# Cross-attention block: attention outputs re-laid through memory, row maxima turned on VectorE

## The edit

- A unit's raw output (`o_raw`, 128 x 256) is stored to memory. After four units, eight loads gather it as numerators and denominators (`od`), rows ordered by head dimension and then head. V's operand has eight columns of ones instead of one, so that every output row finds its denominator. VectorE inverts all denominators at once, 128 x 256, and GpSimd multiplies. The projection uses the rows of Wo in that order (`w_o2`). TensorE's output transposes (`turn_o`, `turn_back`) and their evictions are gone.
- The maxima are transposed by VectorE, after the first chunk of the following unit, into a 128 x 32 tile whose four 32-row groups are stored one by one. `mx_neg` is widened to 32 columns. TensorE's `turn_max` and ScalarE's `take_max` are gone.
- GpSimd's four passes over K for the batch element after the next are made in two of the four units, two passes each, and K's parts are stored one unit sooner.
- The queue on SyncE sends the maxima after the first half of the unit's operand rows, and the second half behind them.
- The projection moves from the first unit of the next batch element to its third; the last batch element's is put among the feed-forward's batches.

```diff
-    MX_STEP, O_STEP, OT_STEP, Y_STEP = 3, 4, 8, 11
+    INV_STEP, Y_STEP = 3, 9
...
             def load_max(u):
...
-                sp.dma_start(mx_scr[par], mx_bf[:, par, :, :]).then_inc(mx_stored, 16)
-                sp.wait_ge(mx_stored, 16 * (u + 1))
+                for a in range(P // 32):
+                    sp.dma_start(mx_scr[par, :, :, 32 * a:32 * a + 32], mx_bf[32 * a:32 * a + HG * QT, par, :, :]).then_inc(mx_stored, 16)
+                sp.wait_ge(mx_stored, 64 * (u + 1))
...
+            def store_o(u):
+                sp.wait_ge(o_done, u + 1 + 4)
+                if u % G == 0 and u >= 2 * G:
+                    sp.wait_ge(od_loaded, 16 * HD * (u // G - 1))
+                sp.dma_start(o_scr[u // G % 2, u % G], o_raw[:, u % 2, :]).then_inc(o_stored[u % 2], 16)
+            def load_o(n_):
+                for p in range(2):
+                    sp.wait_ge(o_stored[p], 16 * G // 2 * n_)
+                sp.wait_ge(oT_ready, n_)
+                heads = o_scr[(n_ - 1) % 2].rearrange("g (h n r) s -> (g h) n r s", h=HG, n=4)
+                for d in range(HD):
+                    sp.dma_start(od[NH * d:NH * (d + 1), :, :], heads[:, 0:2, d, :]).then_inc(od_loaded, 16)
...
             for u in range(G * B):
...
-                    sp.wait_ge(o_done, G * i + g + 1)
+                    store_o(u - 1)
                     if g == 0:
                         sp.wait_ge(k_stored, 48 * (i + 1))
-                    load_unit(i, g)
+                    load_unit(i, g, (0,))
...
+                if 0 < u <= G * (B - 1):
+                    load_unit(i, g, (1,))
+                if u > G and u % G == 1:
+                    load_o(u // G)
...
-                if u % G == 0 and 0 < u // G < B - 1:
-                    store_k(u // G + 1)
-                    if u // G + 2 < B:
-                        load_k(u // G + 2)
+                if u % G == G - 1 and u // G + 2 < B:
+                    store_k(u // G + 2)
+                if u % G == 0 and 0 < u // G < B - 2:
+                    load_k(u // G + 2)
...
-                link(nc.gpsimd.memset(v_op[:, lo:hi, :, :, HD:HD + 1], 1.0))
+                link(nc.gpsimd.memset(v_op[:, lo:hi, :, :, HD:2 * HD], 1.0))
...
-            def normalise(u, slot):
-                turned = o_t.rearrange("p (t j r) -> p t j r", t=QT, j=HG)
-                pool.wait_ge(o_ev, u + 1)
-                link(nc.gpsimd.tensor_tensor(o_inv[:, :, :], turned[:, :, :, HD], one_neg[:, :, :], ALU.pow))
...
+            def normalise(n_):
+                pool.wait_ge(o_inv_ready, n_)
+                pool.wait_ge(y_ps, n_)
+                nc.gpsimd.tensor_tensor(oT, o_num, o_den, ALU.mult).then_inc(oT_ready, 1)
...
-                if i + 2 < B:
-                    split_k(i + 2, g)
+                if i + 2 < B and g in (1, 2):
+                    split_k(i + 2, 2 * g - 2)
+                    split_k(i + 2, 2 * g - 1)
...
+            def turn_max(u):
+                dve.wait_ge(mx_ready, u + 1)
+                if u > 1:
+                    dve.wait_ge(mx_split, 4 * (u - 1))
+                nc.vector.transpose(mx_t[:, u % 2, :], mx_neg[:, u % 2, :]).then_inc(mx_ev, 1)
...
+                if c == 0 and pos:
+                    turn_max(G * i + g - 1)
...
+            def invert(n_):
+                dve.wait_ge(od_loaded, 16 * HD * n_)
+                nc.vector.reciprocal(o_den, o_den).then_inc(o_inv_ready, 1)
...
+                    if g == 2 and t == INV_STEP and i:
+                        invert(i)
...
-            def turn_max(u, par, bank_):
-                pe.wait_ge(mx_ready, u + 1)
-                nc.tensor.transpose(bank(bank_)[0:HG * QT, 0:P], mx_neg[:, par, :], ident[:, :]).then_inc(mxT_ps, 1)
...
-            def turn_o(u, par, bank_):
-                pe.wait_ge(o_done, u + 4)
-                for t in range(QT):
-                    m = nc.tensor.transpose(bank(bank_)[:, t * P:(t + 1) * P], o_raw[:, par, t * P:(t + 1) * P], ident[:, :])
-                m.then_inc(o_turned, 1)
...
             def feed_forward():
-                turn_o(B * G, 1, PV_BANK)
                 widen(1)
-                turn_back(B, PV_BANK)
-                turn_x(2)
-                narrow(0)
-                project_o(B, PV_BANK)
-                widen(2)
-                for b in range(1, B - 3):
+                for b in range(0, B - 3):
                     turn_x(b + 2)
                     narrow(b)
+                    if b == 2:
+                        project_o(B, PV_BANK)
                     widen(b + 2)
```

More of the change, by code:

```diff
@@ L96, in flamingo_block @@
             ORDER += [("s", g_, t_ + 2, 0), ("s", g_, t_ + 2, 1)]
[L97 to L103, removed]
+            if g_ == 2 and t_ == Y_STEP:
                 ORDER.append(("y",))
@@ L168, in flamingo_block @@
         half_neg = sb("half_neg", [P, B * QT], fp32)
-        one_neg = sb("one_neg", [P, QT, HG], fp32)
         ln_sum = sb("ln_sum", [P, B * QT], fp32)
@@ L174, in flamingo_block @@
         mx_part = sb("mx_part", [P, 2, 2, PR, QT, RANGES], fp32)
-        mx_neg = sb("mx_neg", [P, 2, HG * QT], fp32)
-        mx_t = sb("mx_t", [HG * QT, 2, P], fp32)
-        mx_bf = sb("mx_bf", [HG * QT, 2, PARTS, P], bf16)
+        mx_neg = sb("mx_neg", [P, 2, 32], fp32)
+        mx_t = sb("mx_t", [P, 2, 32], fp32)
+        mx_bf = sb("mx_bf", [P, 2, PARTS, 32], bf16)
         q_first = sb("q_first", [P, 2, PARTS, BANK], bf16)
@@ L219, in flamingo_block @@
         w0 = 0
-        oT = work[:, w0:w0 + S]
+        od = sb("od", [P, 2, S], fp32)
+        o_num, o_den = od[:, 0, :], od[:, 1, :]
+        w_o2 = work[:, w0:w0 + D]
         w0 = w0 + S
@@ L234, in flamingo_block @@
         o_raw = work[:, o_rest:o_rest + 2 * S].rearrange("p (b s) -> p b s", b=2)
-        o_q = work[:, o_rest + 2 * S:o_rest + 2 * S + QT * D].rearrange("p (t d) -> p t d", t=QT)
+        oT = work[:, o_rest + 2 * S:o_rest + 3 * S]
         blT_pj = sb("blT_pj", [RANK, D], fp32)
-        o_inv = sb("o_inv", [P, QT, HG], fp32)
         inv_s = sb("inv_s", [P, 4], fp32)
@@ L250, in flamingo_block @@
         m0_scr = nc.dram_tensor("m0_scr", [PARTS, KEYS], bf16, kind="Internal").ap()
+        o_scr = nc.dram_tensor("o_scr", [2, G, P, S], fp32, kind="Internal").ap()
         v_scr = nc.dram_tensor("v_scr", [B, P, KT, D], fp32, kind="Internal").ap()
@@ L325, in flamingo_block @@
         mx_split = sem("mx_split")
-        mxT_ps = sem("mxT_ps")
         mx_ev = sem("mx_ev")
@@ L333, in flamingo_block @@
         o_done = sem("o_done")
-        o_turned = sem("o_turned")
-        o_norm = sem("o_norm")
-        oT_ps = sem("oT_ps")
+        o_stored = [sem(f"o_stored{p}") for p in range(2)]
+        od_loaded = sem("od_loaded")
+        wo2_loaded = sem("wo2_loaded")
+        o_inv_ready = sem("o_inv_ready")
         oT_ready = sem("oT_ready")
@@ L346, in flamingo_block @@
         work_set = sem("work_set")
-        o_ev = sem("o_ev")
         y_ev = sem("y_ev")
@@ L476, in first_rows, with load_unit @@
                                  ext_sb[:, :].unsqueeze(1).to_broadcast([XR, PR, KEYS])).then_inc(ext_out[g], 16)
-            def load_unit(b, g):
-                for hb in range(2):
+            def load_unit(b, g, halves=(0, 1)):
+                for hb in halves:
                     for r0, np_ in ((0, 3), (3, 2), (5, 1)):
@@ L511, in _ @@
             load_k(2)
-            leave(6)
-            leave(7)
             def load_max(u):
@@ L524, in load_max @@
                                  mx_scr[par, PR * QT * hb:PR * QT * (hb + 1), :, :].rearrange("j a q -> a j q")).then_inc(mx_loaded, 16)
+            leave(6)
+            load_max(0)
+            leave(7)
             def load_ffn():
@@ L534, in load_ffn, with load_wo @@
                 sp.dma_start(a_pj, io["L0_ffn_A_proj"]).then_inc(weights_loaded, 16)
+            def store_o(u):
[10 more added lines that the diff above has]
+                    sp.dma_start(od[NH * d:NH * (d + 1), :, :], heads[:, 0:2, d, :]).then_inc(od_loaded, 16)
+            def load_wo():
+                for d in range(HD):
+                    sp.dma_start(w_o2[NH * d:NH * (d + 1), :],
+                                 io["L0_xattn_Wo"].rearrange("(h d) n -> d h n", d=HD)[d]).then_inc(wo2_loaded, 16)
             for u in range(G * B):
@@ L541, in _ @@
                         load_v(i)
-                    sp.wait_ge(o_done, G * i + g + 1)
+                    store_o(u - 1)
                     if g == 0:
                         sp.wait_ge(k_stored, 48 * (i + 1))
-                    load_unit(i, g)
-                if u + 1 < G * B:
-                    load_max(u + 1)
+                    load_unit(i, g, (0,))
+                elif u:
+                    store_o(u - 1)
                 if u == 0:
@@ L551, in _ @@
                     load_unit(0, 3)
+                if u + 1 < G * B:
+                    load_max(u + 1)
+                if 0 < u <= G * (B - 1):
+                    load_unit(i, g, (1,))
```

(117 more changed lines are left out.)

## The program it belongs to

```python
x = x + tanh(g_xattn) * attention(layernorm(x), ctx, ctx, mask, Wq, bq, Wk, bk, Wv, bv, Wo, bo)
x = x + tanh(g_ffn) * ffn(layernorm(x))
# attention: q, k, v = split_heads(...)         # 16 heads of 8
#   scores = q @ k.T / sqrt(8) + mask;  attn = softmax(scores);  out = (attn @ v) @ Wo + bo
# ffn: h = gelu(x @ fake_quant(W_fc).T + b_fc + 2 * lora); h @ fake_quant(W_proj).T + b_proj + 2 * lora
```

## Where the time went without the edit

| | before |
|---|---|
| median of 3 runs, us | 660.8 |
| profiled execution, its own time, us | 661.62 |
| its span, us | 659.3 |
| TensorE matmul busy | 622.4 us (94%) |
| VectorE busy | 549.2 us (83%) |
| ScalarE busy | 547.4 us (83%) |
| GpSimd busy | 278.1 us (42%) |
| mean granted clock | 0.984 |

### Profiler output for the unedited kernel

One profiled execution on the slowest core, in us unless ns is written; L12 is line 12 of the kernel. 1 busy time (PEld: TensorE's weight loads), 2 busy tenths in 40 slices (PEclk: granted clock), 3 DMA queues, 4 the chain that ended last, 5 costly groups with the idle time before them and its releaser, 6 DMA issues.

```text
span 659.3 us, 17025 instructions
## 1 busy us (share of the span) xinstructions
PE 622.4 (94%) x6822; PEld 268.3 (41%) x6822; DVE 549.2 (83%) x652; ACT 547.4 (83%) x1092; POOL 278.1 (42%) x490
## 2 busy tenths in 40 slices
PE   6979989999999999999999999999999999999998
PEld 4746543333333333333333333333333333333487
DVE  7966768999999999999999999999999999964041
ACT  5746658999999999999999999999999999996553
POOL 3045325564275428443834383438342722260100
PEclk9989989999999999999999999999999999998899
DMA  8999982454624262426342624262425242000001
GB/s 302 312 333 354 319 324 53 104 143 94 174 57 108 59 173 57 106 58 172 61 108 55 166 55 114 53 176 51 104 52 127 52 102 51 3 3 1 1 25 42
DMA packets 47354, 77.52 MB, mean 118 GB/s; under 512 B 9871, under 2 KB 32439, under 8 KB 47274
## 3 DMA queue, kind: packets, MB, share of 16 engines
q1 hardware_dynamic: 45140, 71.27, 40.7%
q10 hardware_dynamic: 2134, 5.14, 2.5%
HBM read 49.54 MB, written 26.53 MB: 115 GB/s over the span
## 4 chain that ended last, share of the span: by engine, by line
PE 58%; DVE 18%; ACT 8%; SPq 7%; issue 5%; DMA 4%; POOLq 0%; DVEq 0%; POOL 0%; ACTq 0%
PE ps L1364 24%; DVE mx_part L1041 16%; PE ps L1346 13%; PE ps L1298 12%; ACT pt L898 7%; PE ps L1404 2%; PE ps L1417 2%; SPq L438 2%; DMA k_scr<-mask_q 1%; PE ps L1323 1%; SPq L458 1%; DMA q_ops<-q_scr 1%; DMA q_scr<-q_first 1%; DVE mx_neg L1048 1%; PE ps L1386 1%
## 5 line engine op out<-in xcount | busy, mean ns | idle before, releaser
L1041 DVE TENSOR_REDUCE mx_part<-ps 128x2 f32<-128x800 f32 (+1 forms) x512 | 482.3, 988 | 44.8 <-PE ps L1298 34.4
L898 ACT ACTIVATE pt<-ps 128x512 f32<-128x512 f32 (+1 forms) x832 | 451.9, 596 | 54.1 <-PE ps L1346 40.8
L1364 PE MATMUL ps<-pt,v_op 128*32 128x256 f32 (+1 forms) x3328 | 269.7, 396 | 7.8 <-issue 7.8
L1298 PE MATMUL ps<-k_op,q_ops 54*128 54x400 bf16 (+1 forms) x1024 | 174.3, 337 | 0.4 <-DMA q_ops<-q_scr 0.4
L1346 PE MATMUL ps<-q_ops,k_op 54*128 54x256 bf16 (+1 forms) x1664 | 164.5, 276 | 6.1 <-ACT pt L898 1.8
L1364 PEld LDWEIGHTS ps<-pt,v_op 128*32 128x32 f32 (+1 forms) x3328 | 66.8, 108 | 102.3 <-ACT pt L898 52.4
L1346 PEld LDWEIGHTS ps<-q_ops,k_op 54*128 54x128 bf16 (+1 forms) x1664 | 57.1, 96 | 103.5 <-ACT pt L898 82.2
L1298 PEld LDWEIGHTS ps<-k_op,q_ops 54*128 54x128 bf16 x1024 | 49.5, 93 | 121.2 <-issue 59.7
L641 POOL CAST mx_bf<-mx_t 8x128 bf16<-8x128 f32 x32 | 9.0, 282 | 185.4 <-ACT mx_t L864 174.2
L663 POOL TENSOR_TENSOR o_inv<-work,one_neg 128x8 f32<-128x8 f32 x32 | 52.8, 1649 | 21.3 <-ACT work L879 18.7
L610 POOL CAST k_pool<-k_pool 128x1601 bf16<-128x1601 f32 x7 | 10.7, 1523 | 55.0 <-DMA k_pool<-k_scr 47.5
(11 more groups left out here) (165 smaller groups left out, 442.9 us busy)
## 6 DMA issues: line engine op xcount, KB each, us to landing
k_scr<-k_pool SPq DMA_DIRECT2D x24, 400.2 KB, 5.5
k_op<-k_scr SPq DMA_DIRECT2D x64, 150.1 KB
k_op<-k_scr SPq DMA_DIRECT2D x64, 100.1 KB
v_scr<-v_op SPq DMA_DIRECT2D x8, 768.0 KB
q_ops<-q_scr SPq DMA_DIRECT2D x128, 48.0 KB
v_in<-v_scr SPq DMA_DIRECT2D x8, 768.0 KB
k_pool<-k_scr SPq DMA_DIRECT2D x7, 800.5 KB, 7.6
work<-in_ctx ACTq DMA_DIRECT2D x6, 768.0 KB
```

The costliest lines, as they stand in the source:

```text
L898: act.activation(pt[0:r, slot, hb * BANK:(hb + 1) * BANK], bank(step_bank(g, t, hb))[0:r, :], ACT.Exp).then_inc(exp_done, 1)
L1041: nc.vector.tensor_reduce(mx_part[:, g % 2, :, pr, qt, n], ps[:, 2 * (c % 2):2 * (c % 2) + 2, 0:hi - lo], AX.X, ALU.max).then_inc(s1_done, 1)
L1298: m = nc.tensor.matmul(outs[hb], q1_op[half(hb, 0, KR), slot, pr, qt * P:(qt + 1) * P], kv_k[half(hb, 0, KR), slot, pr, lo:hi], start=(arm ...
L1364: m = nc.tensor.matmul(bank(PV_BANK)[32 * h:32 * h + 32, 0:S], v_op[0:r, g, t, h, :], pt[0:r, (KT * g + t) % 4, (h % 2) * BANK + (h // 2) ...
```

## Measured

The kernel now needs 1.6% less time.

The kernel after takes 649.35 us (median of 4 runs, 647.52 to 650.86) against 660.47 us for the kernel before in the same comparison. The ratio is 0.984, 95% interval 0.981 to 0.988: 1.6% faster. The profiled execution took 647.52 us, the shortest of the four, and its span is 645.7 us.

The account below looks back on a forecast made before the run. The prediction took VectorE to pace the changed units: 6.5 us saved over seven batch elements, 1.5 in the last and 2 in the tail, together 10, so 660.8 becomes 651 us, range 640 to 661.

Parts of the forecast that it names:

- VectorE would set the pace of the changed kernel: Steady units: TensorE would need about 15 us a unit and ScalarE less, VectorE's sixteen chunks 15.1 us.
- VectorE's gap of 0.40 us in each unit was TensorE's: After each fold: TensorE waits for the fold, transposes the maxima, then waits for an exp, leaving VectorE idle 0.40 us.
- VectorE takes a chunk of maxima in 0.942 us from start to start: Row-maximum chunks in each unit: sixteen at 0.942 us make 15.1 us; the fold lengthens one spacing by 0.24.
- The transpose was put at 0.15: VectorE's own transpose of the maxima in each unit, estimated to add 0.15 us.
- the reciprocal at 1.8: One 128x256 reciprocal on VectorE per four units: 1.8 us, estimated from two small ones at near 7 ns a column.
- Four units were to take 63.6 us: One batch element: 61.8 us of VectorE work plus the 1.8 us reciprocal, against 64.5, saving 0.9 us.
- the way of the maxima through memory would hide: Maxima's round trip between units: splits, loads and stores take about 8 us, first scores need them some 10 us later.
- 672 us for late maxima: Strongest way to slower: four small stores queued behind loads, 0.7 us late over 31 units; slower by over 1% 0.12.
- the tail would save 2 us: Kernel's end: the last output's transposes go and its normalisation hides behind other batches, about 2 us.
- The 1.5 us forecast for the last element: Last batch element: short of chunks, paced by TensorE and ScalarE, saves about 1.5 us.

## Review

### Why the prediction was right in time and wrong in three of its steps

**The main cause.** The kernel is 1.6% faster because a unit (four heads of one batch element) got shorter, 15.07 us instead of 15.85, and it got shorter because the transposes left the order of the ring of three PSUM banks that TensorE's scores share with them; it is their place in that order that cost, hardly their work. With nothing but empty places put back into the changed kernel's ring, as many as the old one had, it took 672.71 us, 3.3% more than the changed kernel and 1.7% more than the old one. A unit with two such places went from 15.07 us back to 15.85, the old kernel's value to the hundredth. With only the outputs' part of the change, the place of the maxima's transpose with its work cost 0.40 us a unit and an empty place 0.37. And with the maxima turned by VectorE but their places left empty, an undisturbed batch element took 64.5 us, as before. The gain is 1.6% and not 3.3% because other parts of the change took time: with most of the reciprocal left out the kernel was another 1.3% faster, and late maxima cost 9.0 us at the beginning.

**That VectorE would set the pace of the changed kernel: right.** With 2 instead of 256 columns inverted, the interval with the reciprocal fell from 17.29 to 15.75 us.

**That VectorE's gap of 0.40 us in each unit was TensorE's, from a wait for the last reduction of the maxima (the fold), their transpose and then an exp: half right.** The gap was TensorE's, but it was put down to the transpose. Turning the maxima on VectorE alone left a gap of 0.48 us. The exps stayed in the chain of waits and the transpose was gone from it; and TensorE waits for the further exp because of a bank, as the empty places showed.

**That VectorE takes a chunk of maxima in 0.942 us from start to start: mis-sized.** 13 chunks without a marked gap were taken as VectorE's own rate. Its own rate is 0.919 us, so the old kernel's VectorE was being held back a little in its densest stretch too. With the empty places alone put back, 13 chunks took 12.28 us again, as in the old kernel. Over 16 chunks the difference is 0.37 us a unit. The transpose was put at 0.15 and cost 0.12 from its start to the next chunk's, the reciprocal at 1.8 and took 1.74. Four units were to take 63.6 us and take 62.49, a saving of 2.0 us an element where 0.9 was forecast (seven times 0.9 is 6.3, which the forecast had as 6.5). The 62.49 even holds a wait of 0.53 us, in the unit to which the projection moved, that was not foreseen.

**That the way of the maxima through memory would hide: wrong at the beginning, and it gave back what the chunks had won.** Late maxima made the third, fifth and thirteenth interval between folds 2.7, 4.8 and 1.5 us longer, and TensorE's matmuls waited 9.5 us in all for maxima where they had waited 0.4. The forecast allowed about 8 us for the whole way against 10 us of slack. In steady units the way took about 8 us, and there the maxima were in time. The four stores took 0.7 us of issue each, where the one large store had taken 0.28. At the beginning the maxima share their queue with Q's stores, the loads of Wo and of the feed-forward weights and K's stores, and that queue was not priced. The rest of the slack hangs on the new order: with K's passes and the queue's order put back, the kernel took 671.62 us. The forecast had named 672 us for late maxima, and that the two agree is chance: it had them late by 0.7 us in every unit, and they were late by 2 to 7 us once per element, because GpSimd waited for K's load in front of them.

The Trainium skill, "VectorE: DVE Perf Modes", section "The three transpose paths", says that VectorE transposes 32x32 blocks and not 128x128. The trace agrees: the transpose is a 128x32 instruction of 0.20 us, and its result lies in four groups of partitions, hence the four stores.

**That the tail would save 2 us: open.** From the start of the last attention score to the end, at a clock of 0.97 or more, the time fell from 38.1 to 36.4 us, 1.7 less. But in five other executions with the changed end, which were granted a lower clock in or near this stretch, it took 37.2 to 39.3, and no run changed the tail alone. The 1.5 us forecast for the last element cannot be told from the clock either. The whole stretch behind the last fold shrank by 5.9 us, mostly since the kernel before had a granted clock of 0.66 (the lower level, 1.2 GHz, for much of the time) for 15 us there and the profiled execution after had none.

**The sum.** Forecast: 6.5 in the units, 1.5 and 2 behind them, together 10. Measured in the two traces: 2.0 lost before fold 1, 9.7 gained between folds 1 and 31, 5.9 behind fold 31, together 13.6; by the medians 11.1. The 9.7 are 17.9 by the steady intervals, less 9.9 lost in the kernel after (9.0 of it to late maxima), plus 1.8 that the kernel before had lost too. The forecast of 651 us against 649.35 is close by luck: a gain sized too small and a loss left out nearly cancelled.

### What to carry to other kernels

Where a ring of buffers is shared between pairs and single tiles, count places, not work: put a foreign tile into a bank of its own, or check which banks the next pair falls on. An empty place in the order is a cheap experiment for it. Before an engine's dense stretch is taken as its own speed, look for a stretch in which nothing else could hold it. And when a small transfer is split in four, price the issue of small ones from a row of small ones, and look at what stands ahead of it in every queue it passes, that of the engine that prepares it included.

### What was not expected of the hardware

- Three quarters of a microsecond a unit can go without any row that shows work: in the kernel before TensorE was busy 96 to 97% of the steady windows, yet its work was not what paced them, for with the maxima's transposes taken from it the units took as long.
- The stores of 8 partitions each took 0.69 us of the queue each (2.77 for four), the single store of the same 6 KB before took 0.28.
- A late load of maxima can cost twice. In the fifth interval TensorE's matmuls waited 2.2 us for it (175 to 180 us, 2.81 us busy of 5), from 180 to 185 us the granted clock was 0.50, the lower level, 1.2 GHz, and the interval was 4.8 us longer.
- The large reciprocal takes 1.74 us for 256 columns, 6.8 ns a column, which the estimate of 1.8 us from the two small ones before (165 ns for 2, 208 ns for 8 columns) had foretold within 4%. Their slope carried on from 208 ns, which keeps the fixed part, would have given 1.99.
